# A two-stage convolution block on one core: the same operations in new orders on four engines

## The edit

The calls in the lists are put in other orders, on TensorE, ScalarE, GpSimd and VectorE, in the three kinds of step, the start and the end. No operation is added, removed or resized, and all buffers and semaphores stay. With the calls that do nothing left out, TensorE's list differs in `step_norm` and `drain` only. The parts of the steady steps:

```diff
 # TensorE, step_norm
                 gn_means(chain_at(g))
+                transposes(g, 0, 0)
                 group(g - 1, 1, 0)
-                transposes(g, 0, 0)
...
 # ScalarE, step
                 squares(g, 0, 0, 0)
+                split_left(g)
+                scaled_hi(h_unit(g + 1), 0)
                 squares(g, 0, 0, 1)
                 gelu(g - 2, 1, 1)
-                scaled_hi(h_unit(g + 1), 0)
                 gelu_hi(g - 2, 1, 1)
                 squares(g, 0, 1, 0)
                 squares(g, 0, 1, 1)
                 scaled_hi(h_unit(g + 1), 2)
+                split_x1(unit_at(g + 1), 0)
+                gelu(g, 0, 0)
+                split_x1(unit_at(g + 1), 2)
                 squares(g - 1, 1, 0, 0)
-                split_x1(unit_at(g + 1), 0)
-                split_x1(unit_at(g + 1), 2)
-                gelu(g, 0, 0)
                 squares(g - 1, 1, 0, 1)
 # ScalarE, step_left
                 squares(g, 0, 1, 0)
+                scaled_hi(h_unit(g + 1), 0)
                 squares(g, 0, 1, 1)
-                scaled_hi(h_unit(g + 1), 0)
-                scaled_left_hi(h_unit(g + 1))
                 split_x1(unit_at(g + 1), 0)
+                scaled_hi(h_unit(g + 1), 2)
                 squares(g - 1, 1, 0, 0)
+                gelu(g, 0, 0)
                 squares(g - 1, 1, 0, 1)
-                scaled_hi(h_unit(g + 1), 2)
-                gelu(g, 0, 0)
+                gelu_hi(g, 0, 0)
                 split_x1(unit_at(g + 1), 2)
-                gelu_hi(g, 0, 0)
 # ScalarE, step_norm
                 squares(g, 0, 0, 0)
+                squares(g, 0, 0, 1)
                 gelu(g - 2, 1, 1)
-                squares(g, 0, 0, 1)
                 gelu_hi(g - 2, 1, 1)
                 scaled_hi(h_unit(g + 1), 0)
                 squares(g, 0, 1, 0)
+                scaled_hi(h_unit(g + 1), 2)
                 squares(g, 0, 1, 1)
-                scaled_hi(h_unit(g + 1), 2)
+                gelu(g, 0, 0)
+                scaled_left_hi(h_unit(g + 1))
+                gelu_hi(g, 0, 0)
                 squares(g - 1, 1, 0, 0)
                 squares(g - 1, 1, 0, 1)
...
 # GpSimd, step and step_norm
                 rstd(g - 1, 1, 0)
+                gelu_lo(g, 0, 0)
                 rstd(g - 1, 1, 1)
-                gelu_lo(g, 0, 0)
                 gelu_lo(g, 0, 1)
 # VectorE, step
                 stats_x1(h_unit(g), 1)
-                scaled_left_lo(h_unit(g + 1))
                 final_ab(g - 2)
...
                 scaled_lo(h_unit(g + 1), 2)
+                scaled_left_lo(h_unit(g + 1))
 # VectorE, step_left
                 stats_x1(h_unit(g), 0)
-                split_left_lo(g)
                 residual(h_unit(g), 2)
                 stats_part(g, 2)
                 residual_left(h_unit(g))
+                split_left_lo(g)
                 normalise(g, 0, 1)
                 scaled_lo(h_unit(g + 1), 0)
+                final_ab(g - 2)
+                x1_split_lo(unit_at(g + 1), 0)
+                normalise(g - 1, 1, 0)
+                x1_split_lo(unit_at(g + 1), 2)
                 scaled_lo(h_unit(g + 1), 2)
-                final_ab(g - 2)
-                normalise(g - 1, 1, 0)
-                x1_split_lo(unit_at(g + 1), 0)
-                x1_split_lo(unit_at(g + 1), 2)
                 final_c(g - 2)
 # VectorE, step_norm
+                residual(h_unit(g), 0)
                 gn_stats(chain_at(g), 1)
-                residual(h_unit(g), 0)
                 stats_part(g, 0)
                 gn_stats(chain_at(g), 2)
-                stats_x1(h_unit(g), 0)
                 stats_part(g, 1)
                 gn_stats(chain_at(g), 3)
                 stats_part(g, 2)
                 gn_stats(chain_at(g), 4)
                 normalise(g, 0, 0)
+                stats_x1(h_unit(g), 0)
+                residual(h_unit(g), 2)
+                scaled_lo(h_unit(g + 1), 0)
                 gn_var(chain_at(g), 0)
                 gn_var(chain_at(g), 1)
-                residual(h_unit(g), 2)
                 gn_var(chain_at(g), 2)
-                scaled_lo(h_unit(g + 1), 0)
+                scaled_lo(h_unit(g + 1), 2)
+                normalise(g, 0, 1)
                 gn2_shift(chain_at(g))
                 gn1_shift(chain_at(g), 0)
-                normalise(g, 0, 1)
-                scaled_lo(h_unit(g + 1), 2)
+                final_ab(g - 2)
                 normalise(g - 1, 1, 0)
                 gn1_shift(chain_at(g), 1)
-                final_ab(g - 2)
...
```

More of the change, by code:

```diff
@@ L560, in step @@
                 group(g, 0, 0)
+                h_left(h_unit(g))
                 transposes(g - 2, 1, 1)
@@ L592, in step_left @@
                 transposes(g - 1, 1, 0)
+                w1_shift(chain_at(g))
                 h_shift(chain_at(g))
+            def step_left(g):
+                gn_means(chain_at(g))
+                group(g, 0, 0)
+                transposes(g - 2, 1, 1)
+                h_ab(h_unit(g))
+                group(g, 0, 1)
+                h_c(h_unit(g))
+                w1_shift(chain_at(g))
+                group(g - 1, 1, 0)
+                h_left(h_unit(g))
+                h_shift(chain_at(g))
+                transposes(g, 0, 0)
+                l3_ab(g - 2)
+                group(g - 1, 1, 1)
+                transposes(g, 0, 1)
+                l3_c(g - 2)
+                transposes(g - 1, 1, 0)
             def step_norm(g):
@@ L830, in last @@
                 squares(g - 1, 1, 0, 0)
-                split_left(g)
                 squares(g - 1, 1, 0, 1)
                 gelu(g, 0, 0)
+                gelu_hi(g, 0, 0)
+                split_left(g)
                 split_x1(unit_at(g + 1), 0)
-                gelu_hi(g, 0, 0)
                 split_x1(unit_at(g + 1), 2)
@@ L862, in drain @@
                 gelu(g - 1, 1, 0)
+                gelu_hi(g, 0, 1)
             def weight_means():
@@ L914, in _ @@
             scaled_hi(1, 0)
+            moments(0)
             scaled_hi(1, 2)
-            moments(0)
             first_hi()
             moments(1)
+            scaled_left_hi(U - 1)
             weight_means()
-            scaled_left_hi(U - 1)
             centre(0)
             scaled_hi(U, 0)
+            centre(1)
             scaled_hi(U, 2)
-            centre(1)
             weights_hi(0)
@@ L977, in step_left @@
                 rstd(g - 1, 1, 1)
+                groupnorm_rstd(chain_at(g))
                 gelu_lo(g, 0, 0)
@@ L1352, in first @@
                 stats_part(g, 0)
+                normalise(g - 1, 1, 0)
                 stats_part(g, 1)
+                stats_part(g, 2)
+                residual(h_unit(g), 0)
+                gn_stats(chain_at(g), 0)
                 scaled_left_lo(h_unit(g + 1))
[L1355 to L1358 removed]
                 gn_stats(chain_at(g), 2)
                 gn_stats(chain_at(g), 3)
+                normalise(g, 0, 0)
                 gn_stats(chain_at(g), 4)
                 scaled_lo(h_unit(g + 1), 0)
[L1363 removed]
+                scaled_lo(h_unit(g + 1), 2)
                 gn_var(chain_at(g), 0)
[L1365 removed]
                 gn_var(chain_at(g), 1)
[L1367 removed]
                 gn_var(chain_at(g), 2)
                 normalise(g, 0, 1)
[L1370 removed]
+                x1_split_lo(unit_at(g + 1), 0)
+                stats_x1(h_unit(g), 0)
                 gn1_shift(chain_at(g), 0)
[L1372 removed]
                 gn1_shift(chain_at(g), 1)
+                gn1_shift(chain_at(g), 2)
+                stats_x1(h_unit(g), 1)
+                x1_split_lo(unit_at(g + 1), 2)
+                normalise(g - 1, 1, 1)
+                gn_h_bias(chain_at(g))
                 residual(h_unit(g), 2)
[L1375 to L1378 removed]
                 stats_x1(h_unit(g), 2)
@@ L1478, in last @@
                 gn_w1_bias(chain_at(g), 2)
+                final_c(g - 2)
                 normalise(g - 1, 1, 1)
-                final_c(g - 2)
             def drain(g):
                 normalise(g, 0, 0)
+                gelu_split(g - 2, 1, 1)
+                normalise(g, 0, 1)
                 x1_split_lo(unit_at(g + 1), 0)
-                normalise(g, 0, 1)
-                gelu_split(g - 2, 1, 1)
+                gelu_split(g, 0, 0)
                 x1_split_lo(unit_at(g + 1), 2)
-                gelu_split(g, 0, 0)
                 gelu_split(g, 0, 1)
@@ L1514, in _ @@
             scaled_lo(1, 0)
+            stats_x(range(9, 18))
             scaled_lo(1, 2)
-            stats_x(range(9, 18))
             residual(0, 0)
+            residual(0, 2)
             stats_x1(0, 0)
+            stats_x1(0, 1)
             gn_stats(1, 0)
-            residual(0, 2)
-            stats_x1(0, 1)
             gn_stats(1, 1)
+            residual(1, 0)
             gn_stats(1, 2)
-            residual(1, 0)
             gn_stats(1, 3)
+            gn_stats(1, 4)
             stats_x1(0, 2)
             stats_x1(1, 0)
-            gn_stats(1, 4)
             gn_var(1, 0)
+            stats_x1(1, 1)
             gn_var(1, 1)
```

(23 more changed lines are left out.)

61 lines of the change are left out of this document (19 added, 42 removed).

## What the kernel has to compute

```python
def hadamard_branch(v):               # 192 of 256 columns of a Hadamard matrix / 16, over channels
    y = pad(channels_last(v), 256) @ H
    return channels_first(y[:, :192])

def mlp_branch(v):                    # per position, over 192 channels
    h = einsum('bhwc,oc->bhwo', channels_last(v), W1) + b1
    h = gelu(layernorm(h, g1, beta1))             # exact gelu
    h = einsum('bhwc,oc->bhwo', h, W2) + b2
    h = gelu(layernorm(h, g2, beta2))
    h = einsum('bhwc,oc->bhwo', h, W3) + b3
    return channels_first(h)

x = x + hadamard_branch(group_norm(x, groups=32))
x = x + mlp_branch(group_norm(x, groups=32))
```

## Baseline

| | us |
|---|---|
| median of 3 runs | 990.19 |
| lowest, highest | 986.34, 994.72 |
| profiled execution, its own time | 997.34 |
| its span in the trace | 995.6 |
| TensorE busy | 879.8 (88%) |
| VectorE busy | 873.8 (88%) |
| ScalarE busy | 804.5 (81%) |
| GpSimd busy | 581.0 (58%) |
| mean granted TensorE clock | 0.942 |

### Its profile

The page is one execution under the profiler, slowest core; times in us unless marked ns, Lnnn a source line. Parts: engine busy times, 40 slices in busy tenths (PEclk is TensorE's granted clock), DMA queues, the critical chain, the costliest instruction groups (busy, mean ns, idle before and its releaser), DMA issues.

```text
span 995.6 us, 22579 instructions
## 1 busy us (share of the span) xinstructions
PE 879.8 (88%) x8521; PEld 585.7 (59%) x8521; DVE 873.8 (88%) x1467; ACT 804.5 (81%) x2348; POOL 581.0 (58%) x413
## 2 busy tenths in 40 slices
PE   0557898989999998999999898999999899999987
PEld 0125666656666666666666565666666666666663
DVE  6889899999989998998999999998989989886556
ACT  2827797997979797997989797987879789888982
POOL 0303576575656576575567576575657657668660
PEclk9667998999989998998999999998989999999999
DMA  9360032242223233231324223232323111012113
GB/s 268 100 161 1 2 122 74 67 127 67 87 68 105 65 98 96 66 110 54 96 65 129 65 86 109 67 96 67 96 65 99 33 33 65 33 33 65 57 41 96
DMA packets 49021, 80.45 MB, mean 81 GB/s; under 512 B 11537, under 2 KB 11665, under 8 KB 48785
## 3 DMA queue, kind: packets, MB, share of 16 engines
q1 hardware_dynamic: 48912, 79.01, 26.1%
HBM read 40.45 MB, written 38.54 MB: 79 GB/s over the span
## 4 chain that ended last, share of the span: by engine, by line
DVE 46%; PE 33%; POOL 11%; ACT 6%; issue 3%; DMA 1%; SPq 1%; DVEq 0%; ACTq 0%
PE tm L534 8%; DVE z L1315 8%; DVE bn L1158 6%; POOL ge_lo L957 5%; POOL rs L949 5%; PE hl L443 5%; DVE bn L1089 4%; DVE X L1133 4%; PE tm L529 4%; PE tp L546 3%; ACT z L719 3%; DVE gsq_ch L1193 3%; PE hl L335 2%; PE hl L448 2%; DVE x_lo L1294 2%
## 5 line engine op out<-in xcount | busy, mean ns | idle before, releaser
L949 POOL TENSOR_TENSOR rs<-ssq,neg_half 128x4 f32<-128x4 f32 x196 | 220.4, 1126 | 282.2 <-ACT z L719 281.2
L719 ACT ACTIVATE z<-tm 128x194 f32<-128x194 f32 x784 | 249.8, 336 | 131.0 <-PE tm L534 129.0
L957 POOL TENSOR_TENSOR ge_lo<-ge,ge_hi 128x512 f16<-128x512 f32 (+1 forms) x190 | 325.3, 1731 | 31.9 <-ACT ge_hi L749 31.9
L1315 DVE TENSOR_TENSOR z<-tm,rs 128x768 f32<-128x768 f32 x196 | 186.2, 950 | 41.4 <-POOL rs L949 41.1
L731 ACT ACTIVATE ge<-tp,par 128x512 f32<-128x512 f32 x196 | 153.4, 783 | 16.8 <-PE tp L546 15.0
L719 ACT ACTIVATION_READ_ACCUMULATOR z<-tm 128x1 f32 x784 | 166.4, 212 | 0.1
L749 ACT ACTIVATE ge_hi<-ge 128x512 f16<-128x512 f32 (+1 forms) x190 | 160.2, 853 | 2.9
L546 PE MATMUL tp<-cst,z 128*128 128x128 f32 x784 | 127.0, 287 | 9.0 <-DVE z L1315 7.4
L546 PEld LDWEIGHTS tp<-cst,z 128*128 128x128 f32 x784 | 89.9, 147 | 32.7 <-DVE z L1315 18.3
L534 PE MATMUL tm<-w_hi,ge_hi 128*128 128x192 f16 x392 | 103.2, 263 | 0.0
L534 PE MATMUL tm<-w_hi,ge_lo 128*128 128x192 f16 x392 | 102.7, 262 | 0.0
(11 more groups left out here) (199 smaller groups left out, 2229.5 us busy)
## 6 DMA issues: line engine op xcount, KB each, us to landing
X<-x SPq DMA_DIRECT2D x48, 512.0 KB, 3.8
out<-X SPq DMA_DIRECT2D x48, 512.0 KB, 2.9
X<-x SPq DMA_DIRECT2D x96, 128.0 KB, 4.0
out<-X SPq DMA_DIRECT2D x96, 128.0 KB, 3.0
X<-weights SPq DMA_DIRECT2D x1, 1024.0 KB, 11.4
XL<-x SPq DMA_DIRECT2D x16, 32.0 KB, 3.2
out<-left SPq DMA_DIRECT2D x2, 256.0 KB, 3.1
cst<-consts SPq DMA_DIRECT2D x1, 320.0 KB, 5.9
```

The costliest lines, as they stand in the source:

```text
L719: last = nc.scalar.activation(z[n][:, 2 * h + k, i * TW:(i + 1) * TW], tm[h][:, i, k * TW:(k + 1) * TW], ACT.Square, scale=float(C) ** -0. ...
L949: nc.gpsimd.tensor_tensor(rs[n][:, 2 * h:2 * h + 2, :], ssq[n][:, 2 * h:2 * h + 2, :], neg_half[0:TT, 0:4].rearrange("p (i k) -> p i k", i=2),
L957: nc.gpsimd.tensor_tensor(ge_lo[n][:, g % 2, PART[h], :], ge[n][:, PART[h], :], ge_hi[n][:, g % 2, PART[h], :], ALU.subtract).then_inc(s_g ...
L1315: nc.vector.tensor_tensor(z[n][:, 2 * h:2 * h + 2, 0:2 * C].rearrange("p k (i o) -> p i k o", i=2), tm[h][:, :, 0:2 * TW].rearrange("p i ( ...
```

## Expected

The prediction took TensorE and VectorE, both nearly always busy, as the bounds. About 1.4 us saved per period, some 22 us, less 7 us for new waits, gave 15 us: 975 us, range 950 to 1000.

## Measured

New time over old: 0.9612, so faster.

The changed kernel took 953.57 us (median of 4 runs, 949.29 to 956.52) against 992.46 us for the kernel before (986.34 to 995.75) on the same chip. The ratio is 0.9612, 95% interval 0.9548 to 0.9676: 39 us less, where 15 were forecast.

A forecast was written before the change was run, and what follows sets the result against it.

The forecast's parts named there:

- near two limits in the steady part: Steady part: TensorE busy 186.11 and VectorE 188.63 of 200 us, no work removed; TensorE idle about 4 us per period.
- the 5.0 us of stalls in a period of three steps: Chain of waits: ge_lo 1.2, rs 1.4, gsq_ch 1.8, left_lo 0.65 us too long; 80 us over 16 periods, a ceiling.
- VectorE and GpSimd operations hold each other: On the chain of waits, operations of either engine stretch because the other is at work; new orders can give this back.
- meet ge_lo once and not twice: Third step: the three statistics operations follow each other, so should meet ge_lo once; gsq_ch was counted 1.8 us too long.
- the term for savings in the sum: Steady periods: about 1.4 us saved in each, net of ScalarE's later squares and GpSimd's earlier ge_lo; some 22 us.
- 7 us were taken off for new waits: Whole kernel: 7 us subtracted from the savings for waits that come in place of the removed stalls.
- the feared one: Two steps of three: rstd behind ge_lo delays layer 2's normalise, 1.0 us in 32 steps, 1022 us; slower by over 1%: 0.20.
- The stalls of GpSimd's own operations: One period's chain: rs takes 2.41 us for 1.01, three-part ge_lo 5.56 for 4.38; 1.4 and 1.2 us too much.

The follow-up runs named there:

- the fastest kernel tried: The changed kernel with one-input statistics operations, and in step_left VectorE's final_c ahead of scaled_lo(h_unit(g + 1), 2): 930.93 us, ratio 0.9400 to the kernel before.

## Looking back

### Why the gain was forecast at less than half its size

The main cause of the measured outcome: in every third step (`step_norm`) the group statistics leave VectorE 0.9 us earlier, TensorE waits 0.8 us for them and not 1.7, and its granted clock falls behind this wait in six of thirteen such steps and not in twelve, so that this step takes 20.17 us for 22.49. That is 30.2 of the 43.0 us between the two profiles. About half of the 2.32 us is clock: with the wait filled by useless matmuls in both kernels the clock stayed at 1.00, the step took 20.71 and 19.51 us, and the kernels 975.31 and 944.29 us. VectorE's order of that step, put alone into the kernel before, brought about 20 us (975.63 us, ratio 0.9798), and one call of 0.60 us moved out from between the statistics operations brought 12 us by itself (980.79 us, ratio 0.9879). Which of the other moves in VectorE's list bring the rest of the 20 us was not parted. The start brought 7 to 10 us when it alone was changed (986.18 us, ratio 0.9903), and the two other steps 7 (988.36 us, ratio 0.9928).

Point by point:

- The prediction had the kernel near two limits in the steady part, TensorE busy 186.11 and VectorE 188.63 of 200 us, and the 5.0 us of stalls in a period of three steps out of reach, since TensorE was idle for only about 4. For VectorE that was right: in the fastest kernel tried, at 930.93 us, it is busy 197.38 of 200 us. TensorE's busy time was no fixed limit, since it had half-speed time in it: 0.101 us for a matmul record before, 0.098 in the fastest kernel, whose period is 4.1 us shorter with TensorE still idle for 4.5 us in 200.
- That VectorE and GpSimd operations hold each other was right. The statistics' product of four elements (gsq_ch) took 1.9 us beside a ge_lo, GpSimd's subtraction for the low part of a gelu result, and in a form with one input the same work took 0.8 us with the ge_lo running; the kernel before took 967.40 us with that edit. The Trainium skill, SBUF — State Buffer, section Who interferes with whom, says that a VectorE instruction with two SBUF inputs contends with a GpSimd instruction that reads SBUF, and that the second one waits until the first is done. The traces agree: two operations of 64 elements took 2.15 and 1.18 us and ended within 0.1 us of GpSimd's two ge_lo.
- The prediction wanted the three statistics operations, put one behind the other, to meet ge_lo once and not twice. That was right for half of the run only: before, two of them were held in the first seven steps of the main loop (0.57 and 1.94 us where they take 0.16 when free), and one in the next six (2.06 us). After the change one still is, for 1.51 and then 1.27 us. Some 0.8 us of stall left per such step. The gain came about as much from the 0.60 us call that no longer stands between them, and the shorter stall goes with a ge_lo that begins 0.7 us earlier: with ScalarE's old lists in the changed kernel it begins 0.5 us later again, the stall is 0.5 us longer, and the kernel takes 969.21 us.
- The step that failed is the term for savings in the sum, 1.4 us a period net of costs. The measured sum is 2.56 us a period (2.32 in the third step, 0.24 in the others), 33 us in the thirteen periods where 22 were counted for sixteen. What it lacked is TensorE's clock, 1.1 us of the 2.56. That the remaining 1.4 us equal the count is luck: the moves that brought them are in part others than those it counted. After a wait of 1.7 us TensorE ran at half speed for most of 6.7 us, and the matmuls up to the third layer took 5.40 us; with the wait filled by useless matmuls and the statistics no earlier they took 3.40 us and the kernel 975.31 us. The changed kernel stands between, at 4.24 us. The low clock could be seen in the trace of the kernel before (the same twelve matmuls of a layer took 2.04 us behind that wait and 1.10 elsewhere), and the prediction had no term for it. The Trainium skill, TensorE: Matmul & The Clock Gate, section What's actually happening, gives the two levels of 1.2 and 2.4 GHz that the rows show as 0.50 and 1.00.
- 7 us were taken off for new waits, too many. Such waits did come (TensorE now stands 0.6 to 0.9 us for VectorE's `z` at the end of `step_left`), but two others of 0.5 and 1.0 us in that step went or shrank, and it became 0.2 us shorter. No cost of the feared one, GpSimd's power operation (`rstd`) behind a ge_lo, can be measured: with GpSimd's old lists, and the two small operations of `scaled_left_lo` (xsl_lo) out of the way of ge_lo, the kernel takes 953.42 us, the same as the changed one. The ge_lo in question was also mis-sized: it is the 512-element one of 1.16 us, not that of 2.13 us.
- The start was priced at nothing. It brought 7 to 10 us alone, and 8.2 of the 43.0 us between the profiles. Part of it was visible: two operations of 64 elements took 1.74 and 1.59 us there. With the savings term (11 us short), the waits (7) and the end (1.4) this makes up the whole way from 15 to 43 us.
- The stalls of GpSimd's own operations (1.4 and 1.2 us a period in the chain of waits of one period) hardly left: the mean rstd went from 1126 to 1087 ns and the 512-element ge_lo from 1282 to 1314 ns.

What the new orders were meant to give back, stalls of VectorE and GpSimd, they gave back only in part: busy time of the two engines fell by 19 us of 1455. That the stalls matter all the same shows in what a bad meeting costs. With GpSimd's old lists in the changed kernel, two such stalls (2.15 and 1.18 us) stand right ahead of VectorE's normalise in every `step`, which takes 19.73 us for 16.46, and cost 52 us (1006.38 us).

### What to carry to other kernels

Price a late small operation by what waits for it: here one call of 0.60 us, moved off the way of the statistics, let TensorE start 0.46 us earlier and brought 12 us (6 to 18) in 15 or so steps. Part of such a gain is clock, which fell behind the wait and came back only microseconds later. Look at the granted clock behind each wait of TensorE, and fill the wait with useless matmuls once, to see what the clock alone costs.

Rather than search for an order in which two engines seldom meet, take the second SBUF input away from the tiny operations on the chain: six small one-input operations for three brought at least as much as any reordering of one step tried here (ratio 0.9753 against 0.9798 and 0.9819), and together with all the new orders the kernel takes 935.88 us.

When one engine's list is changed, look at where its neighbours' held operations now stand: the same two VectorE operations cost 0.5 us or 3.3 us in a step, as GpSimd's list decides.

### What the runs showed of the hardware that was not expected

Behind a wait of 1.6 to 1.8 us the clock was granted at 0.50 for up to 7 us in eleven of twelve steps, and stayed at 1.00 in one; behind waits of 0.7 to 1.1 us it was 0.50 for some 3 us in six of twelve; behind waits of 0.3 us on average (one-input statistics in the changed kernel) in none. The same wait and the same lists gave different clocks: with unchanged steady lists the mean `step_norm` was 22.49, 22.27, 22.05, 21.43 and 22.58 us in five profiles (the kernel before, and four with the new start or pieces of it). That goes with the spread of the times: the kernel before ran from 985.68 to 999.67 us on one chip, the changed kernel with the wait filled from 944.06 to 945.06 us.

Not only two-input operations are held. In the kernel before with one-input statistics, the per-partition scaling of gst as 128x2 or 128x4 float32, which has one SBUF tensor input, was held: two of them took 1.02 us, the first of these ending as GpSimd's ge_lo did, and in another place one took 1.49 us; it takes 0.23 us when free. The four 128x1 operations just ahead (0.81 us together) ran while the same ge_lo did. No run here tells what in the width makes the difference.
